# Bias sums moved into the accumulator before the experts, and the last sum shared out between VectorE and TensorE

**Profile.** How to read it: one execution, slowest core, us unless ns; L and a number is a source line. 1 busy time by engine, 2 the same in 40 slices (tenths; PEclk the granted TensorE clock), 3 DMA queues, 4 the chain that set the end, 5 groups by cost and what they waited for, 6 DMA issues and landing times.

```text
span 600.0 us, 14418 instructions
## 1 busy us (share of the span) xinstructions
PE 545.3 (91%) x4060; PEld 503.4 (84%) x4060; DVE 403.0 (67%) x889; ACT 328.7 (55%) x664; POOL 280.0 (47%) x251
## 2 busy tenths in 40 slices
PE   5999999999999899996639999999999999999863
PEld 4988988888988788885529999999999999999721
DVE  2636656656668667775347978788887878888306
ACT  2424333333346455554117777778788778778505
POOL 5550000000015636555530566776767677675713
PEclk9999999999999989997558999999999999999988
DMA  8799999950001313232167999999999999998495
GB/s 274 269 385 386 384 384 386 386 171 0 1 2 50 125 61 114 79 114 79 61 214 232 279 255 269 248 261 254 262 270 250 261 254 267 259 259 216 50 270 175
DMA packets 91900, 127.71 MB, mean 213 GB/s; under 512 B 6801, under 2 KB 63057, under 8 KB 91873
## 3 DMA queue, kind: packets, MB, share of 16 engines
q1 hardware_dynamic: 76384, 107.22, 54.0%
q0 software_dynamic: 14592, 19.93, 16.4%
q10 hardware_dynamic: 896, 0.23, 0.2%
HBM read 62.58 MB, written 64.78 MB: 212 GB/s over the span
## 4 chain that ended last, share of the span: by engine, by line
PE 79%; DVE 6%; issue 5%; DMA 3%; ACT 2%; another core or an unknown queue 2%; POOL 1%; DVEq 0%; SPq 0%; POOLq 0%; ACTq 0%
PE ps L364 19%; PE ps L366 19%; PE ps L365 18%; PE ps L1010 3%; PE ps L825 2%; PE ps L898 2%; PE ps L861 2%; PE ps L890 2%; PE ps L882 1%; PE ps L1056 1%; PE ps L951 1%; PE ps L944 1%; DMA x_all<-in_x 1%; PE ps L948 1%
## 5 line engine op out<-in xcount | busy, mean ns | idle before, releaser
L635 POOL DMA_INDIRECT expert_sum<-yb,home_row x78 | 163.4, 2095 | 97.7 <-DVE home_row L1667 78.2
L364 PE MATMUL ps<-gT_h,w_h 128*128 128x256 f32 x320 | 94.5, 295 | 1.8 <-issue 1.3
L364 PE MATMUL ps<-w_h,h_h 128*128 128x256 f32 x320 | 90.8, 284 | 0.9 <-DVE h_l L1653 0.7
L366 PE MATMUL ps<-gT_h,w_l 128*128 128x256 f32 x320 | 91.4, 286 | 0.0
L365 PE MATMUL ps<-gT_l,w_h 128*128 128x256 f32 x320 | 91.2, 285 | 0.0
L365 PE MATMUL ps<-w_l,h_h 128*128 128x256 f32 x320 | 90.6, 283 | 0.0
L366 PE MATMUL ps<-w_h,h_l 128*128 128x256 f32 x320 | 90.5, 283 | 0.0
L582 POOL DMA_INDIRECT expert_rows<-x_all,idx x64 | 62.9, 982 | 33.0 <-issue 19.2
L1653 DVE TENSOR_TENSOR h_l<-hf,h_h 128x1024 fp32r<-128x1024 f32 x39 | 47.8, 1225 | 35.1 <-ACT h_h L1268 30.5
L1261 ACT ACTIVATE hf<-ps,b1s 128x256 f32<-128x256 f32 x156 | 61.3, 480 | 16.1 <-PE ps L366 15.7
L364 PEld LDWEIGHTS ps<-gT_h,w_h 128*128 128x128 f32 x320 | 62.1, 194 | 2.4 <-issue 1.5
(11 more groups left out here) (252 smaller groups left out, 1315.5 us busy)
## 6 DMA issues: line engine op xcount, KB each, us to landing
expert_rows<-zeros SPq DMA_DIRECT2D x32, 1152.0 KB, 14.3
w1f<-in_L_ffn_w SPq DMA_DIRECT2D x40, 512.0 KB
w2f<-in_L_ffn_w SPq DMA_DIRECT2D x40, 512.0 KB
xg<-expert_rows SPq DMA_DIRECT2D x40, 288.0 KB
total<-expert_sum SPq DMA_DIRECT2D x16, 256.0 KB, 5.9
expert_sum<-zeros SPq DMA_DIRECT2D x10, 256.0 KB, 9.8
x_all<-in_x SPq DMA_DIRECT2D x8, 256.0 KB, 7.0
expert_sum<-x_all SPq DMA_DIRECT2D x8, 256.0 KB
```

The source lines that it names most:

```text
L364: pe.matmul(o, ah, bh, start=first, stop=False)
L366: return pe.matmul(o, al, bh, start=False, stop=last)
L635: pool.indirect_dma_start(out=sums[p], out_offset=bass.IndirectOffsetOnAxis(ap=home_row[:, p, c:c + 1], axis=0), in_=yb[:, p, c], in_offse ...
```

**Old kernel.**

| | before |
|---|---|
| median of three runs | 598.84 us |
| the profiled execution: its time, its span | 601.77 us, 600.0 us |
| TensorE (PE) busy | 545.3 us, 91% |
| VectorE, ScalarE, GpSimd busy | 403.0, 328.7, 280.0 us |
| chain that ended last | PE 79%, DVE 6%, issue 5%, DMA 3% |
| TensorE busy in 350 to 380 us | 30.00 of 30 us |
| ScalarE eviction of 128x512 at the hand-over | 0.60 us |

**Reference program.**

```python
# x: (2, 1024, 256) float32; ctx: (2, 64, 256)
x = layernorm(x + self_attention(x))              # one head, 1024 keys
x = layernorm(x + cross_attention(x, ctx))        # 16 heads, 64 keys
# mixture of experts: E = 16, top K = 4, hidden 512
c = renormalised top-4 softmax(x @ router_w + router_b)    # (2048, 16)
for e in range(16):
    acc += (gelu(x @ w1[e] + b1[e]) @ w2[e] + b2[e]) * c[:, e]
x = layernorm(x + acc)
```

**Patch.** The second accumulator is no longer filled with zeros, except for its spare rows. The bias term of each tile is computed between the stages (the first half with the last tile's routing, the second after it), evicted by ScalarE to `total`, and stored to the second accumulator: 1 MB before the first expert's loads, 1 MB behind the second step's weight load. In the tail VectorE adds the two accumulators in SBUF for nine tiles, and TensorE adds them for the other seven, with two 256-column products each, once both halves of a pair have landed. The scatters to the experts' slots count on a semaphore per choice and parity instead of per parity.

```diff
@@ -341,7 +341,7 @@
         lmk = count("lmk"); lws = count("lws"); lwi = count("lwi")
         pos_ps = count("pos_ps"); lcar = count("lcar"); lpm = count("lpm"); lat = count("lat")
         lidx = count("lidx")
-        sc_dma = [sem(f"sc_dma{p}") for p in range(2)]
+        sc_dma = [[sem(f"sc_dma{p}{r}") for r in range(K)] for p in range(2)]
         tb = sem("tb"); tb_ps = sem("tb_ps"); tb_dve = sem("tb_dve"); b1_ok = sem("b1_ok")
 
         f_x = [sem("f_x0"), sem("f_x1")]; f_w1 = [sem("f_w10"), sem("f_w11")]
@@ -353,10 +353,9 @@
         gel_part = sem("gel_part"); hh_part = sem("hh_part"); hl_part = sem("hl_part"); yok_part = sem("yok_part")
         hm = count("hm"); hmon = count("hmon"); hmrow = count("hmrow")
 
-        sh_in = sem("sh_in"); sh_pe = sem("sh_pe"); sh_act = sem("sh_act"); ld_sum = sem("ld_sum")
+        sh_in = sem("sh_in"); sh_pe = sem("sh_pe"); sh_act = sem("sh_act"); eb = sem("eb"); xb = sem("xb"); ld_sum = sem("ld_sum")
         pair_in = [sem(f"pair_in{m}") for m in range(NT // 2)]
-        odd_in = [sem(f"odd_in{m}") for m in range(NT // 2)]
-        pe_sum = sem("pe_sum"); ebns = sem("ebns"); ebna = sem("ebna"); evar = sem("evar"); erst = sem("erst"); shift_ok = sem("shift_ok"); eo = sem("eo")
+        etot = sem("etot"); pe_sum = sem("pe_sum"); ebns = sem("ebns"); ebna = sem("ebna"); evar = sem("evar"); erst = sem("erst"); shift_ok = sem("shift_ok"); eo = sem("eo")
         st_o = sem("st_o")
 
         def mm3(pe, o, ah, al, bh, bl, first, last):
@@ -411,14 +410,17 @@
             sp.dma_start(xg_dram[E * CAP:E * CAP + SLOT, :].rearrange("(p c) d -> p c d", p=P),
                          zeros[:]).then_inc(ld_zero, 16)
             sp.dma_start(sums[0][TOKENS:TOKENS + SLOT, :].rearrange("(p c) d -> p c d", p=P), zeros[:, :, 0:D]).then_inc(ld_zero, 16)
-            with sp.Fori(0, TOKENS // SLOT + 1) as i:
-                sp.dma_start(sums[1][ds(i * SLOT, SLOT), :].rearrange("(p c) d -> p c d", p=P), zeros[:, :, 0:D]).then_inc(ld_sum, 16)
+            sp.dma_start(sums[1][TOKENS:TOKENS + SLOT, :].rearrange("(p c) d -> p c d", p=P), zeros[:, :, 0:D]).then_inc(ld_zero, 16)
 
 
             for j in range(TPB // 2):
                 sp.wait_ge(x2, done(4 * j + 3))
                 for b in range(B):
                     store_tiles(sp, sums[0], x_all, b * TPB + 2 * j, 2)
+            sp.wait_ge(xb, 4)
+            for b in range(B):
+                store_tiles(sp, sums[1], total, b * TPB, 4)
+
             sp.wait_ge(tb, 1)
             def place_of(t):
                 return sp.value_load(tab[0:1, ds(t, 1)], min_val=0, max_val=E * CAP)
@@ -446,7 +448,8 @@
             load_up(0, 0, first)
             places = [place_of(t) for t in range(2)]
             for p in range(2):
-                sp.wait_ge(sc_dma[p], 16 * K * (NT // 2))
+                for r in range(K):
+                    sp.wait_ge(sc_dma[p][r], 16 * (NT // 2))
             for t in range(2):
                 load_rows(t, t, places[t])
             load_down(0, 0, first)
@@ -456,6 +459,10 @@
                     load_rows(t, p, place_of(t))
                 if not (isinstance(t, int) and t == 0):
                     load_up(t, p, expert_of(t))
+                if isinstance(t, int) and t == 1:
+                    sp.wait_ge(xb, 8)
+                    for b in range(B):
+                        store_tiles(sp, sums[1], total, b * TPB + 4, 4)
 
             def load_down_step(t, p, k):
                 if not (isinstance(t, int) and t == 0):
@@ -466,7 +473,7 @@
 
 
             def load_sum(p, half, m):
-                sp.dma_start(half[:, 2 * m:2 * m + 2], sums[p][m * 2 * P:(m + 1) * 2 * P, :].rearrange("(a p) d -> p a d", p=P)).then_inc((pair_in, odd_in)[p][m], 16)
+                sp.dma_start(half[:, 2 * m:2 * m + 2], sums[p][m * 2 * P:(m + 1) * 2 * P, :].rearrange("(a p) d -> p a d", p=P)).then_inc(pair_in[m], 16)
 
             for c in range(2):
                 sp.wait_ge(st_y[0][c], more * 16 + 16 * PAIRS_LEAST)
@@ -581,7 +588,7 @@
             def send(t, p, k, r):
                 pool.indirect_dma_start(
                     out=xg_dram, out_offset=bass.IndirectOffsetOnAxis(ap=idx[:, t, r:r + 1], axis=0),
-                    in_=x_all[:, p * TPB + tile_of(k)], in_offset=None).then_inc(sc_dma[p], 16)
+                    in_=x_all[:, p * TPB + tile_of(k)], in_offset=None).then_inc(sc_dma[p][r], 16)
 
             def ready(t):
                 pool.wait_ge(lidx, done(t))
@@ -614,7 +621,7 @@
             steady = [(1, causal), (3, root2), (4, dispatch)]
             ending = [(4, dispatch_half), (3, root2), (4, dispatch_other)]
             closing = [(4, dispatch_first), (3, root2), (4, dispatch_rest)]
-            pool.wait_ge(ld_zero, 16 * (E * CAP // (4 * SLOT) + 2))
+            pool.wait_ge(ld_zero, 16 * (E * CAP // (4 * SLOT) + 3))
             for t in range(NT + 4):
                 for skew, fn in steady if t <= NT else ending if t == NT + 1 else closing:
                     if 0 <= t - skew < NT:
@@ -626,7 +633,7 @@
                 pool.wait_ge(yok, done(t))
                 pool.wait_ge(hmrow, done(t))
                 if isinstance(t, int) and t == 0:
-                    pool.wait_ge(ld_sum, 16 * (TPB + TOKENS // SLOT + 1))
+                    pool.wait_ge(ld_sum, 16 * (TPB + 4))
                 elif not (isinstance(t, int) and t < 2):
                     for c in range(2):
                         pool.wait_ge(st_y[p][c], 16 * k)
@@ -922,18 +929,18 @@
 
             def turn_shares(half, bank):
                 pe.wait_ge(sh_in, half + 1)
-                for a in range(2):
-                    mm = pe.transpose(ps[:, bank, a * P:(a + 1) * P], shares[:, half, a], ident[:])
+                for b in range(B):
+                    mm = pe.transpose(ps[:, bank, b * P:(b + 1) * P], shares[:, half, b], ident[:])
                 mm.then_inc(sh_pe, 1)
 
-            def bias_sums(half):
+            def bias_sums(half, bank):
 
                 pe.wait_ge(sh_act, half + 1)
-                for a in range(2):
+                for b in range(B):
                     for i in range(4):
                         rows = slice(2 * E * i, 2 * E * (i + 1))
-                        m = i // 2 * (NT // 4) + half * 2 + i % 2
-                        pe.matmul(ps[:, m, a * D:(a + 1) * D], shT[rows, half * 2 + a], b2s[rows], start=a == 0, stop=False, skip_group_check=True)
+                        mm = pe.matmul(ps[:, bank + i, b * D:(b + 1) * D], shT[rows, half * B + b], b2s[rows], start=True, stop=True)
+                mm.then_inc(eb, 1)
 
             def project(t, p, k):
                 pe.wait_ge(coca, done(t))
@@ -957,6 +964,9 @@
                 pe.wait_ge(coc, done(upto(t, 1)))
                 pe.matmul(ps[:, 6, D:D + E], tri_r[:], mk[:, p], start=True, stop=True)
                 pe.matmul(ps[:, 6, D + E:D + 2 * E], ones_r[:], mk[:, p], start=True, stop=True).then_inc(pos_ps, 1)
+                if isinstance(t, int) and t == NT - 1:
+                    pe.wait_ge(cpc, done(NT - 1))
+                    bias_sums(0, 0)
 
             def last_scores(t, p, k):
                 scores(t, p, k)
@@ -989,7 +999,9 @@
             pe.wait_ge(lgb, done(NT - 1))
             pe.wait_ge(x2, done(NT - 1))
             turn_shares(1, 6)
+            bias_sums(1, 4)
             pe.wait_ge(tb_dve, TABLE_STEPS)
+            pe.wait_ge(xb, 4)
             pe.transpose(ps[0:2, 1, 0:NSTEP], tabf[:], ident[0:NSTEP, 0:NSTEP])
             pe.transpose(ps[0:E, 1, NSTEP:2 * NSTEP], stepe[:], ident[0:NSTEP, 0:NSTEP]).then_inc(tb_ps, 1)
             pe.wait_ge(ld_c, 16 * 7)
@@ -997,7 +1009,7 @@
             for j in range(KI):
                 mm = pe.matmul(ps[:, 1, 2 * P + j * NSTEP:2 * P + (j + 1) * NSTEP], b1r[:, j * P:(j + 1) * P], stepeT[:], start=True, stop=True)
             mm.then_inc(tb_ps, 1)
-            pe.wait_ge(sh_act, 2)
+            pe.wait_ge(xb, 8)
             pe.wait_ge(tb, 1)
             pe.wait_ge(b1_ok, 1)
@@ -1048,15 +1060,10 @@
             pipeline_upto(pe, more, [(0, turn_g), (1, up), (2, down)], closing={(down, 1): down_halved})
 
 
-            pe.wait_ge(yok, more * 2 + (2 * PAIRS_LEAST + BIAS))
-            for half in range(2):
-                bias_sums(half)
-            for m in range(NT // 2):
-                pe.wait_ge(pair_in[m], 32)
-                pe.matmul(ps[:, m], ident[:], total[:, 2 * m:2 * m + 2].rearrange("p a d -> p (a d)"), start=False, stop=False, skip_group_check=True)
-            for m in range(NT // 2):
-                pe.wait_ge(odd_in[m], 16)
-                pe.matmul(ps[:, m], ident[:], total2[:, 2 * m:2 * m + 2].rearrange("p a d -> p (a d)"), start=False, stop=True, skip_group_check=True).then_inc(pe_sum, 1)
+            for m in range(1, NT // 2):
+                pe.wait_ge(pair_in[m], 48)
+                pe.matmul(ps[:, m, 0:D], ident[:], total[:, 2 * m + 1], start=True, stop=False)
```

(35 more changed lines are left out.)

**Outcome.** Slower: a run takes 0.7% more time than it did.

The changed kernel took 604.98 us (median of 20 runs, 598.38 to 607.69) beside 599.48 us for the kernel before (20 runs); the ratio is 1.007, with a 95% interval of 1.0041 to 1.01. So it is slower by about 4.2 us (2.5 to 6.0 us). The prediction was 599.4 us with a range of 597.2 to 602.0.

A forecast was written before the change was run, and what follows sets the result against it. TensorE was taken to bound the kernel between hand-over and tail, with VectorE setting the tail's pace. The terms summed as 598.8 + 0 (tail) + 0.8 (hand-over) = 599.6; the prediction was 599.4 us, range 597.2 to 602.0.

The forecast's parts named there:

- 0.68 on no change: Whole kernel: chance 0.68 that the time stays within the no-change band, beside 0.12 for faster and 0.20 for slower.
- The expert stage is bound by TensorE and nothing changes there: Between the hand-over and the tail: TensorE bounds the kernel, so no change in time.
- The tail gives 0, since VectorE starts 3 us earlier and a pair costs 1.5 us instead of 1.15: Tail: VectorE's earlier start and its added additions cancel, 0 us, between -1 and +1.
- The estimate: Tail: VectorE can start at about 582, when the first pair's second half should be in (581.5 to 582.5).
- the prediction's sum: Tail: 582 + 1.9 + 7 x 1.5 = 594.4, the last variance step at the moment of before.
- the prediction's best case: Tail and store: VectorE starts at 581, reads SBUF faster, 1.35 us a pair, store hides: about 596.5; faster 0.12.
- The removed bias products ran inside the wait for the transfers: Tail of the old kernel: the bias products, 2.01 us, ran while transfers were awaited.
- At the hand-over the products and evictions go into idle time: Attention to experts: bias products use idle TensorE time, eight evictions idle ScalarE time; no time given to them.
- The first store delays the row load by 0.3 to 1.5 us: Hand-over: 1 MB store ahead of weight and row loads, about 3 us transfer; first expert product 0.3 to 1.5 us later.
- The second store falls where TensorE has its data ahead: Expert stage: the second store meets a TensorE whose data is already ahead; no separate cost in the sum.
- The removed zero writes were far from any wait: Zero fills of the second accumulator: removing them touches no wait; no gain in the sum.

The follow-up runs named there:

- the second trace of the changed kernel: The changed kernel run once more, unaltered, in a later session: 605.11 us beside 602.89, ratio 1.0019 (0.998 to 1.0058).
- the trace of 35.09 us: Kernel before with bias products, evictions and their waits between the stages, old tail, no stores of bias sums: 600.82 us beside 598.14, ratio 1.0056.

**Why the prediction was wrong.**

The prediction was 599.4 us with 0.68 on no change; the changed kernel took 604.98 us beside 599.48, ratio 1.007 (1.0041 to 1.01). **The main cause is in two places of about 2 us each: the new tail takes 2.1 us longer, since VectorE's added work costs more than its earlier start gives; and the first expert product comes 1.9 us later, since the bias products between the stages hold TensorE and with it the step table (the places of the experts' rows, on which their loads hang).** The tail, from the last expert product to the end, averages 34.75 us in six traces that have its code, beside 32.63 us in two traces of the old structure, one of them with a store added; the hand-over, from the last scatter into the experts' slots to the first expert product, averages 11.9 us in seven traces with the products ahead of the table, beside 10.05. With the tail alone changed the kernel was at 1.0066 (1.0032 to 1.0101) of before, with the products and their evictions alone added between the stages at 1.0056 (1.0027 to 1.0085). The other way round the times show less: with the old tail's code put back and the rest of the change kept the kernel took 604.69 us, at 1.0072 (1.0032 to 1.0112). The intervals are too wide to divide the 4.2 us between the two by time; only the stages of single traces divide it. Those of the second trace of the changed kernel add up to 298.3 us against 294.5 before, 3.7 us more.

- *The expert stage is bound by TensorE and nothing changes there.* Nearly right: 251.9 to 252.5 us in most traces beside 251.7.
- *The tail gives 0, since VectorE starts 3 us earlier and a pair costs 1.5 us instead of 1.15.* This failed by two of its sizes, the start by 0.8 us and the chain of eight pairs by 1.0 us. VectorE starts 2.0 us earlier (15.6 us behind the last expert product on average, 17.6 in the old kernel). The estimate had been 14.8, but the first loads of the sums are now issued beside the last scatter and SyncE waits 1.4 to 2.9 us for it to land before it can load the other half (0 and 0.3 us in the old kernel). From VectorE's start to the end of the kernel it is 19.0 to 19.2 us instead of 15.0. These 4.1 us lie ahead of the last variance step, which came 13.4 us behind VectorE's start where the prediction's sum has 12.4: the first pair's add took 0.69 us, and the pairs follow at 1.8, 1.7, 1.7 and then 1.6 us. An add of 256 columns took 0.42 us, not 0.33 (0.69 for 512 columns leaves about 0.15 us that does not shrink with the width), and the wait of VectorE for its own add comes on top. The next three pairs also waited, 0.1 to 0.2 us each, for the half that TensorE delivers; its granted clock had fallen to 0.50 (1.2 GHz) in the 16 us without work. Nor was SBUF faster to read, as the prediction's best case had it: two statistics took 0.75 us from SBUF and 0.76 us from PSUM.
- *The removed bias products ran inside the wait for the transfers.* Nothing shows otherwise. With the old tail's code but no products there the tail took 33.72 and 35.09 us, with both back 33.38, and in the old structure 32.50 and 32.76. Part of that spread is TensorE's clock: the trace of 35.09 us did its first additions at 1.2 GHz for 5.9 us (granted clock 0.50). But a changed kernel's tail is 0.6 us or more longer even with all of the old tail in it. There the first load of the sums is issued 4.2 to 4.4 us behind the last expert product instead of 4.8 to 5.1, yet takes 4.2 to 4.4 us to land instead of 2.8 to 2.9, so TensorE's first addition comes 8.4 to 8.9 us behind that product instead of 7.6 to 8.0. Why it is issued earlier is not settled.
- *At the hand-over the products and evictions go into idle time.* This is the step that failed there. The forecast gave them no time at all. The time was idle, but the transposes of the step table stand behind the products in TensorE's program. The only size at hand was a record of 2.01 us for sixteen, at 2.4 GHz. At 1.2 GHz, and told by when ScalarE could start behind them, the second eight took 3.95 to 4.72 us in six of the seven traces that have them ahead of the table. So the table was cast 2.4 to 2.5 us behind the last slot scatter's issue, where the old kernel has 0.1 us, the first rows were issued 5.8 to 6.5 us behind it instead of 4.2, and the chain to them ran over the table instead of over the scatter. With neither store there it still took 11.8 us; without products and stores 9.3 us.
- *The first store delays the row load by 0.3 to 1.5 us.* A real cost, mostly hidden behind the late table. In the one trace with the table on time the last scatter took 4.95 us to land instead of 4.00 and the hand-over 10.69 us, 0.6 us more. With the table moved ahead of the second eight products the hand-over is 11.5 us; that the scatter's landing sets the start there is inferred.
- *The second store falls where TensorE has its data ahead.* Wrong in some executions: TensorE waited 0.2 to 1.9 us for the third step's rows, and 2.2 us when the store alone was added to the old kernel, whose time did not move (0.9984, 0.9943 to 1.0025). Dropping it left the kernel at 1.0075 of before, so it is not what the medians show.
- *The removed zero writes were far from any wait.* Nothing shows otherwise: with all of them back and both stores gone the kernel was at 1.0081 (1.0048 to 1.0113).

On the products that share the array by rows, the Trainium skill, "TensorE: Matmul & The Clock Gate", section "Measured speedup vs the span model", gives a measured speedup of 3.07 times for four row tiles of 32 rows and 512 columns. One trace agrees: 256-column float32 products of full height follow each other at 0.85 us at 1.2 GHz in the tail, eight would take 6.8 us, and eight small ones took 2.16, 3.1 times less. In the other traces with the same order they took 3.95 us or more, at most 1.7 times less, so here the factor could not be relied on. (Behind the table, in the one kernel so ordered, eight took 2.6 us.)

What is open: why the eight products took 2.2 us in one execution and twice that in six others, with the same granted clock on record (0.5); and the last 0.6 us of the tail, which no variant brought back. The loss also differs by chip or by day: 1.0019 (0.998 to 1.0058) when the changed kernel was timed again, and with the old tail and its products put back the kernel was at 1.0007 (0.9973 to 1.0042) in the same session. The changed kernel's stages from the last slot scatter on were 3.7 us longer in that session's trace all the same, so the part ahead of the scatter, whose end moved by up to 19 us between traces, may hide or add to the loss; no run isolates it.

**What to carry to other kernels.**

Work put into an engine's idle time still stands in that engine's queue: look at what small, urgent step comes behind it (here two transposes of a table on which the experts' loads hang), and put the work behind that step. The duration of a short product in a trace is modelled (2.09 us on record for eight, while the engine that waits for them started 3.95 to 4.72 us behind their start); take its end from the engine that waits for it, at the clock of that stage. When an engine off the path is handed an addition to start a serial chain sooner, multiply the addition by the length of the chain: 2.0 us sooner was paid for eight times, with 0.45 to 0.7 us a pair.

**What the runs showed that was not expected.**

- The landing of the last even scatter is seen by SyncE 3.8 to 3.9 us behind its issue in the changed kernel and its variants, but 4.3 to 4.6 us in both kernels with the old structure. Bias products put back beside it did not change that. An earlier landing did not help: the first load, issued up to 0.2 us behind the last scatter and not 0.6 to 0.9 us, took 4.0 to 4.4 us to land instead of 2.8 to 2.9 (3.1 us where that scatter was issued 0.8 us behind the load).
- The same binary ended cross-attention at 289 us in one trace and at 308 us in another. TensorE's clock is a part of it: it stood at 1.2 GHz for 13 us in the first and 32 us in the second before the last slot scatter. But another variant had 13 us as well and ended at 299 us, so the rest is open. One trace of a slower kernel had the shortest span of all (589.6 us).
